# Expert-ordered rows, early loads of half of them, and a scan whose inputs and sums change engine

## What was changed

There are three parts. First, in the first mixer of the first half (c == 0) VectorE makes the products du * B itself. TensorE sums the states of the first two of three channel blocks by matrix multiplications with the identity into PSUM. The first low part of the weights on GpSimd waits until that mixer's y is there.

Second, the two rows of a token are ordered by expert number and no longer by score: row 0 belongs to the lower-numbered expert. The scores are swapped to match, and their computation is moved from the router to the start of the expert loop.

Third, for the second half the kernel computes how many scatters experts 0 to 6 need, waits for these alone and reads all row 0s, 18 tiles of 128 x 512, into buffers of their own. The row 1s are read after the last scatter. The stores of the second half's images move from ScalarE's queue to GpSimd's.

```diff
+HELD = 12
+        low_stores = sb("low_stores", [P, 2], i32)
+        held_too = sb("held_too", [P, TL - HELD - GRING, CH], f32, comb)
+        held = sb("held", [P, HELD, CH], f32, held_rows)
...
 sync:
+            rows = y_dram[1][0:2 * HALF].rearrange("(k t p) c -> k p t c", k=2, p=P)
+            sp.wait_ge(low_counted, 1)
+            sp.wait_ge(scored, 2)
...
+            low = [sp.value_load(low_stores[0:1, r:r + 1], min_val=16, max_val=16 * NM) for r in range(2)]
+            for r in range(2):
+                sp.wait_ge(y_stored[r], low[r])
+            for t in range(0, HELD, 4):
+                sp.dma_start(held[:, t:t + 4, :], rows[0, :, t:t + 4, :]).then_inc(held_loaded, 16)
+            sp.wait_ge(gt_ready, TL)
+            sp.dma_start(g12[:, :, 0, :], rows[0, :, HELD:HELD + GRING, :]).then_inc(held_loaded, 16)
+            sp.dma_start(held_too[:, :, :], rows[0, :, HELD + GRING:TL, :]).then_inc(held_loaded, 16)
             for r in range(2):
                 sp.wait_ge(y_stored[r], y_stores(1, r))
             for t in range(TL):
                 n = TL + t
                 if t >= GRING:
                     sp.wait_ge(gt_ready, n - GRING + 1)
-                sp.dma_start(g12[:, n % GRING, :, :], y_by_tile[t]).then_inc(g_loaded[n % GRING], 16)
+                sp.dma_start(g12[:, n % GRING, 1, :], rows[1, :, t, :]).then_inc(g_loaded[n % GRING], 16)
 gpsimd:
-                for j in range(JC):
+                for j in range(JC if c else 0):
                     for part in range(2):      # du * B
...
+                    if r == 0:
+                        pool.wait_ge(y_ready, 1)   # low_parts
...
+            for b in range(IB):
+                pool.wait_ge(f_added, TL + -(-S * (b + 1) // P))
+                pool.dma_start(out[IB + b].rearrange("(k p) s -> p k s", p=P), X[:, :, image_of(1, b)])\
+                    .then_inc(stored_last, 16)
 tensor, mixer:
+                if c == 0:
+                    for j in range(JC - 1):
+                        for part in range(2):
+                            yield step(20 + 5 * j + part)
+                            pe.wait_ge(weighted, c * 2 * JC + 2 * j + part + 1)
+                            for n in range(part * NS // 2, (part + 1) * NS // 2):
+                                last = pe.matmul(PS[:, 5, j * TT:(j + 1) * TT], ident, a1[:, j % 2, n, :],
+                                                 start=n == 0, stop=n == NS - 1)
+                            last.then_inc(yr_ready, 1)
 scalar, combine:
+                    if h:
+                        act.wait_ge(held_loaded, 16 * (HELD // 4 + 2))
+                        low = (held[:, t, :] if t < HELD else g12[:, t - HELD, 0, :] if t < HELD + GRING else
+                               held_too[:, t - HELD - GRING, :])
-                    while (stores + 1) * S <= (t - 1) * P:
+                    while h == 0 and (stores + 1) * S <= (t - 1) * P:
 vector, mixer:
+                def inputs(j, part):
+                    if j + part == 0:
+                        v.wait_ge(du_ready, c + 1)
+                    if j:
+                        v.wait_ge(scanned, c * 2 * JC + 2 * (j - 1) + part + 1)
+                    ns = halves[part]
+                    v.tensor_tensor(db[:, ns, :], du[:, j:j + 1, :].broadcast_to((P, NS // 2, TT)), Bb[:, ns, :],
+                                    ALU.mult).then_inc(db_ready, 1)
-                order = [(scan, 0), (weigh, 0), (scan, 1), (total, 0), (weigh, 1), (scan, 2), (total, 1), (weigh, 2),
-                         (total, 2)]
+                order = [(inputs, 0), (scan, 0), (inputs, 1), (weigh, 0), (scan, 1), (inputs, 2), (weigh, 1), (scan, 2),
+                         (weigh, 2), (total, 2)] if c == 0 else [...]
 vector, router:
+                link(v.tensor_tensor(Q["sw"], Q["k1"], Q["k"], ALU.is_lt))
+                link(v.tensor_tensor(Q["lo"], Q["k1"], Q["k"], ALU.max))
+                link(v.tensor_tensor(A["oh1"], by_expert(w8), by_tile(Q["lo"]), ALU.is_equal))
+                link(v.tensor_tensor(A["oh2"], A["O"], A["oh1"], ALU.subtract))
-                link(v.tensor_tensor(score[:, h, 0, :], Q["m1"], Q["den"], ALU.mult))
-                link(v.tensor_tensor(score[:, h, 1, :], Q["m2"], Q["den"], ALU.mult))
```

More of the change, by code:

```diff
@@ L277, in metaformer @@
         names = ("log", "e", "p", "oh1", "oh2", "t", "O", "pe")
-        q18 = {n: sb("q_" + n, [P, TL], f32, route) for n in ("mx", "sm", "rs", "m1", "m2", "k", "den", "pf")}
+        q18 = {n: sb("q_" + n, [P, TL], f32, route) for n in ("mx", "sm", "rs", "m1", "m2", "k", "den", "pf", "k1", "sw", "lo")}
         scT = {n: sb("s_" + n, [P, E1, TL], f32, route) for n in ("tot", "inc", "exc", "cmp", "mask")}
@@ L286, in metaformer @@
         route.close()
+        held_rows = ExitStack()
+        held = sb("held", [P, HELD, CH], f32, held_rows)
+        held_rows.close()
         w8 = rout[:, 0:E1]
@@ L347, in metaformer @@
         gs_ready, gt_ready = sem("gs_ready"), sem("gt_ready")
-        f_ready, f_added, stored = sem("f_ready"), sem("f_added"), sem("stored")
+        low_counted, held_loaded, scored = sem("low_counted"), sem("held_loaded"), sem("scored")
+        f_ready, f_added, stored, stored_last = sem("f_ready"), sem("f_added"), sem("stored"), sem("stored_last")
         def tile_of(h, t):
@@ L511, in _ @@
                 down_there(n)
+            rows = y_dram[1][0:2 * HALF].rearrange("(k t p) c -> k p t c", k=2, p=P)
+            sp.wait_ge(low_counted, 1)
+            sp.wait_ge(scored, 2)
+            for g in range(XNR // LG):
+                sp.wait_ge(xn_stored[g], 2 * 16 * NLG // (XNR // LG))
+            low = [sp.value_load(low_stores[0:1, r:r + 1], min_val=16, max_val=16 * NM) for r in range(2)]
[6 more added lines that the diff above has]
+            sp.dma_start(held_too[:, :, :], rows[0, :, HELD + GRING:TL, :]).then_inc(held_loaded, 16)
             for r in range(2):
                 sp.wait_ge(y_stored[r], y_stores(1, r))
-            y_by_tile = y_dram[1][0:2 * HALF].rearrange("(k t p) c -> t p k c", k=2, p=P)
             for t in range(TL):
@@ L519, in _ @@
                     sp.wait_ge(gt_ready, n - GRING + 1)
-                else:
-                    sp.wait_ge(gt_ready, TL)
-                sp.dma_start(g12[:, n % GRING, :, :], y_by_tile[t]).then_inc(g_loaded[n % GRING], 16)
-            sp.wait_ge(stored, 16 * B)
+                sp.dma_start(g12[:, n % GRING, 1, :], rows[1, :, t, :]).then_inc(g_loaded[n % GRING], 16)
+            sp.wait_ge(stored, 16 * IB)
+            sp.wait_ge(stored_last, 16 * IB)
         @block.gpsimd
@@ L999, in patch @@
                     act.wait_ge(target_ready, 1)
+                    act.wait_ge(scored, 1)
                     for g in range(XNR // LG):
@@ L1056, in mixer @@
                             act.wait_ge(a1_zero, c + 1)
-                        if j == 2 and part == 0:
+                        if j == 2 and c == 0:
+                            act.wait_ge(yr_ready, 2 * (j - 2) + part + 1)
+                        elif j == 2 and part == 0:
                             act.wait_ge(yr_ready, c * 2 * JC + 2 * (j - 1))
@@ L1245, in combine @@
                         load_rows(t + GRING - 1)
-                    act.wait_ge(g_loaded[n % GRING], 16 * (n // GRING + 1))
+                    if t == 0:
+                        act.wait_ge(scored, h + 1)
+                    if h:
+                        act.wait_ge(held_loaded, 16 * (HELD // 4 + 2))
+                        low = (held[:, t, :] if t < HELD else g12[:, t - HELD, 0, :] if t < HELD + GRING else
+                               held_too[:, t - HELD - GRING, :])
+                    else:
+                        act.wait_ge(g_loaded[n % GRING], 16 * (n // GRING + 1))
+                        low = g12[:, n % GRING, 0, :]
                     if n >= 2:
                         act.wait_ge(gt_ready, n - 1)
-                    act.activation(gs[:, n % 2, :], g12[:, n % GRING, 0, :], ACT.Copy, scale=score[:, h, 0, t:t + 1])\
+                    act.activation(gs[:, n % 2, :], low, ACT.Copy, scale=score[:, h, 0, t:t + 1])\
                         .then_inc(gs_ready, 1)
-                    while (stores + 1) * S <= (t - 1) * P:
+                    while h == 0 and (stores + 1) * S <= (t - 1) * P:
                         yield from store(h, stores, at + 4 * t + 3)
                         stores += 1
-                while stores < IB:
+                while h == 0 and stores < IB:
                     yield from store(h, stores, at + 4 * TL + 8)
@@ L1404, in mixer @@
                 tokens = [slice(part * TT // 2, (part + 1) * TT // 2) for part in range(2)]
+                def inputs(j, part):
[6 more added lines that the diff above has]
+                                    ALU.mult).then_inc(db_ready, 1)
                 def scan(j, part):
-                    if j >= 2 and part == 0:
+                    if j >= 2 and c == 0:
```

(50 more changed lines are left out.)

## The program it belongs to

```python
x = x + L0_conv(_ln_c(x), ...)        # mixer of layer 0
t = _to_tokens(x)                      # (16, 288, 512)
t = t + L0_ffn(_ln_t(t), gate_up_proj, down_proj)
...
# mixer: pool to 3x3 tokens, layer norm, in_W, depthwise conv, silu, then a scan over 9 tokens
delta = softplus(dlt @ dt_W + dt_b)
def step(state, inp):
    u_l, d_l, B_l, C_l = inp
    k1 = A[None] * state + B_l[:, None, :] * u_l[:, :, None]
    state = state + d_l[:, :, None] * k1
    y_l = jnp.einsum('bdn,bn->bd', state, C_l)
    return (state, y_l)
y = (ys + u * D_param) * silu(z)
out_tok = y @ out_W                    # upsampled bilinearly to 24 x 12
# feed-forward of layer 0: token i goes to expert i % 4, silu(gate) * up, down
# feed-forward of layer 1: each token goes to its best 2 of 8 experts
probs = softmax(hs @ router_gate.T)
topk_scores, topk_idx = top_k(probs, 2)
topk_scores = topk_scores / sum(topk_scores)
out[token] += score * expert_down(silu(gate) * up)   # for both experts of the token
```

## Baseline

| | before |
|---|---|
| time, median of 3 | 1248.44 us (1244.89 to 1253.18) |
| the profiled execution: its time, its span | 1251.55 us, 1249.4 us |
| busy: PE, DVE, ACT, POOL | 83%, 59%, 38%, 31% |
| first mixer's multiply du * B on POOL starts | 73.38 us |
| first matmul with out_W (L728) starts | 102.20 us |
| first POOL low part of the weights (L581) starts | 91.96 us |
| first feed-forward matmul (L637) starts | 141.66 us |
| last scatter to y_dram (L604) is issued | 1203.6 us |
| reads of the rows of the second half (L522) | 1206.37 us to 1236.15 us |
| last stores of images are issued | 1244.42 us |

### Its profile

How to read it: one execution, slowest core, us unless ns; L and a number is a source line. 1 busy time by engine, 2 the same in 40 slices (tenths; PEclk the granted TensorE clock), 3 DMA queues, 4 the chain that set the end, 5 groups by cost and what they waited for, 6 DMA issues and landing times. The chain is left out here.

```text
span 1249.4 us, 17948 instructions
## 1 busy us (share of the span) xinstructions
PE 1041.8 (83%) x5852; PEld 873.9 (70%) x5852; DVE 735.8 (59%) x1378; ACT 475.4 (38%) x987; POOL 389.6 (31%) x302
## 2 busy tenths in 40 slices
PE   6825788689888997797798998799769999999964
PEld 3513688679887787686786667667657888888842
DVE  5777767977565569876674433765347344443325
ACT  3361136413223236224503335634452344443322
POOL 1144236434531114221212232622231443333310
PEclk9966788889888998999789999999888999999975
DMA  9317248666785377665553557543661689986349
GB/s 286 134 42 244 78 142 288 209 228 215 253 288 183 131 259 262 215 221 202 197 208 138 178 174 250 186 144 123 215 225 62 213 330 349 366 296 239 104 154 342
DMA packets 96357, 261.58 MB, mean 209 GB/s; under 512 B 9945, under 2 KB 50873, under 8 KB 80401
## 3 DMA queue, kind: packets, MB, share of 16 engines
q1 hardware_dynamic: 54680, 147.44, 33.2%
q10 hardware_dynamic: 27832, 67.91, 16.2%
q0 software_dynamic: 13760, 45.10, 10.3%
HBM read 168.59 MB, written 91.82 MB: 208 GB/s over the span
## 5 line engine op out<-in xcount | busy, mean ns | idle before, releaser
L637 PE MATMUL ps<-sb_xnH,sb_ring 128*128 128x288 f32 x512 | 169.5, 331 | 35.8 <-DMA sb_ring<-w_dram 16.6
L581 POOL TENSOR_TENSOR sb_ring<-sb_raw,sb_ring 128x1024 fp32r<-128x1024 f32 x48 | 125.8, 2629 | 234.1 <-ACT sb_ring L1133 234.1
L921 PE MATMUL ps<-sb_w,sb_xtH 128*128 x344 | 154.8, 450 | 14.2 <-DVE sb_hh L1736 12.2
L604 POOL DMA_INDIRECT y_dram<-sb_ysb,sb_target x86 | 87.0, 1011 | 245.1 <-ACT sb_ysb L1223 228.3
L638 PE MATMUL ps<-sb_xnH,sb_ring 128*128 128x288 f32 x512 | 160.1, 313 | 0.0
L639 PE MATMUL ps<-sb_xnL,sb_ring 128*128 128x288 f32 x512 | 159.5, 312 | 0.0
L1729 DVE TENSOR_TENSOR sb_xtL<-ps,sb_xtH 128x512 fp32r<-128x512 f32 x86 | 59.4, 691 | 145.5 <-ACT sb_xtH L1203 139.9
L923 PE MATMUL ps<-sb_w,sb_xtH 128*128 x344 | 140.3, 408 | 0.0
L922 PE MATMUL ps<-sb_w,sb_xtL 128*128 x344 | 139.4, 405 | 0.0
L637 PEld LDWEIGHTS ps<-sb_xnH,sb_ring 128*128 128x128 f32 x512 | 105.3, 206 | 42.6 <-DMA sb_ring<-w_dram 18.0
L595 POOL DMA_INDIRECT sb_xs<-xn_dram,sb_source x86 | 88.1, 1024 | 67.4 <-DVE sb_source L1648 35.8
(11 more groups left out here) (221 smaller groups left out, 2301.8 us busy)
## 6 DMA issues: line engine op xcount, KB each, us to landing
w_dram<-sb_ring SPq DMA_DIRECT2D x48, 1024.0 KB, 6.6
sb_w<-w_dram SPq DMA_DIRECT2D x48, 1024.0 KB
sb_ring<-w_dram ACTq DMA_DIRECT2D x24, 1024.0 KB, 6.3
sb_raw<-in_w_ffn SPq DMA_DIRECT2D x24, 512.0 KB, 4.4
sb_raw<-in_w_ffn SPq DMA_DIRECT2D x48, 256.0 KB, 4.4
sb_X<-in_x SPq DMA_DIRECT2D x16, 576.0 KB, 8.8
xn_dram<-sb_XN ACTq DMA_DIRECT2D x18, 512.0 KB, 6.7
sb_g<-y_dram ACTq DMA_DIRECT2D x18, 512.0 KB
```

Source lines behind the costliest of these rows:

```text
L581: pool.tensor_tensor(to[:, 1, :], raw[:, r % 2, :], to[:, 0, :].bitcast(f32), ALU.subtract)\
L604: pool.indirect_dma_start(y_dram[h], bass.IndirectOffsetOnAxis(ap=target[:, h, m:m + 1], axis=0), ysb[:, r, :], None).then_inc(y_stored[r] ...
L637: pe.matmul(out_ap, w[0], xh, start=start, stop=False)
L921: pe.matmul(PS[:, 1, :], xtH[:, i % 2, k, :], wh, start=k == 0, stop=False)
```

## A guess before measuring

Two exposed stretches on the path to the end, the first mixer (VectorE) and the reading back (DMA, with VectorE's combining about equal), gave 1248.4 - 5 - 11 = 1232.4 us, taken as 1233, range 1226 to 1241.

## Timing with the edit

New time over old: 0.9904, so faster.

| | before | after |
|---|---|---|
| time, median of 8 runs each | 1249.3 us (1244.89 to 1253.18) | 1237.53 us (1234.36 to 1242.75) |
| ratio to before, 95% interval | | 0.9904 (0.988 to 0.9928) |
| the profiled execution: its time, its span | 1251.55 us, 1249.4 us | 1234.36 us, 1232.5 us |
| first out_W matmul of the first mixer | 102.2 us | 97.6 us |
| first feed-forward matmul | 141.7 us | 140.0 us |

The change made the kernel 12 us faster. The prediction's sum had 16 us, and its forecast of 1233 us was 15 us under the 1248.4 us known then. The measured ratio of 0.9904 lies on the line between "faster by over 1%", which had been given a chance of 0.73, and "within 1%", which had 0.25.

What follows compares the result with a forecast made beforehand.

Steps and rivals of the forecast that it cites:

- The prediction's sum: Whole kernel: 5 us less in the first mixer and 11 less at the end, 1248.4 - 5 - 11 = 1232.4 us.
- the term for the last store: End of the kernel: 3 to 4 us for the last store, within an end of 32 us.
- the predicted gain of the end: Reading back after the last expert: 32 us instead of 43, so 11 us less.
- a shorter stretch by bytes: Reading back: 4.72 MB of row 0s read early, the remaining 9.44 MB needing 24 us at 398 GB/s.
- the prediction's 1.43 (0.75 + 0.68): Reading back: VectorE's combining takes 0.75 + 0.68 us for each of 18 tiles, about 24 us in all.
- The room beside the last expert: During the last expert: DMA engines only 0.14 busy, so the 4.72 MB of row 0s fit in there.
- The fear that they would hold back the last expert's scatters by 5 us: Last expert, part of the strongest opposing case, 1253 us: early reads delay its scatters by 5 us; slower by over 1%: 0.02.
- The first mixer was forecast at 5 us: First mixer, from B's landing to y: VectorE alone takes about 23.5 us against 28.8, 5 us less.
- the sum of its steps: First mixer, VectorE alone: products 5.2, scans 7.8, weightings 5.2, remaining sum 2.3, end of y about 2.3: 22.8 us.
- TensorE's sums: First mixer: the sums moved to TensorE fall where it idles; no time was charged for them.
- The 1.74 us that the prediction took for two weightings alone: First mixer: two multiplications take VectorE 1.74 us alone, against 3.76 beside GpSimd; basis of 5.2 us for six.
- the shift carries through whole: First mixer to feed-forward part, which began at 141.66 us: later low part costs nothing, so the 5 us reach the end.

## Looking back

### Why the prediction was right in direction and a third too large

The measured outcome, 1249.3 to 1237.5 us, lies inside the predicted range of 1226 to 1241 us and has two causes. The larger is the end of the kernel: it took 43.0 us from the first read behind the last scatter and takes 35.9 us now. The smaller is the first mixer. Without the mixer's part the change brought 8.9 us by its ratio of 0.9929 (7.2 us by the stages of the trace); the mixer's part alone brought 4.2 us (0.9966).

**The step that failed is the term for the last store.** The prediction took 3 to 4 us for it and only remarked that stores issued by software may trail a little. From VectorE's last addition to the end it was 3.7 us before and 7.7 us after, because the stores were moved to GpSimd's queue. Of the 7.7 us, 4 are a rest in which no engine and no DMA works; in two other kernels with all of these stores on GpSimd's queue this rest was 3.7 us. With the last two of the eight stores issued by ScalarE and nothing else changed, the end behind the last addition took 3.8 us, the rest in it 0.9 us, and the kernel took 1227.9 us, ratio 0.9843 (0.9801 to 0.9885). These 4 us make up the difference between the predicted gain of the end, 11 us, and the one found, 7.1 us. The Trainium skill, page DMA: Bandwidth & Descriptors, gives in its section "Specifications" a first-byte latency of about 1 us for DMAs from GpSimd and 0.6 us for those from SyncE or ScalarE; the measured 4 us lie at the other end of a transfer, behind its last byte, and no run here shows the first-byte figures.

**The gain of the reading had the right size for a half-wrong reason, which is luck.** Predicted was a shorter stretch by bytes: half of 9.44 MB read early, the DMA engines being full. The stretch from the first read behind the last scatter to VectorE's last addition did fall from 39.3 to 28.2 us. But with the early reads kept and all stores put back on ScalarE it was 34.8 us, so the bytes brought 4.5 us. The other 6.6 us came, once the bytes were halved, from something the prediction did not name: ScalarE no longer waits in its own program for VectorE's additions before it issues a store and makes the next scaled copy. In the kernel with all stores back on ScalarE VectorE lost 1.27 us to it at each of six images, and so it did in the kernel before, where the DMA engines were full as well. Moving the stores with all rows still read late was not tried, so what the move is worth by itself is open. The kernel after runs mostly at VectorE's own pace, 1.26 us a tile, with waits for rows of 1.0, 1.0 and 0.4 us; the prediction's 1.43 (0.75 + 0.68) was a little more than that pace, since the two steps overlap.

**The room beside the last expert was read rightly.** The early reads raised the traffic there from 53 to 388 GB/s, and TensorE was busy for all of those 10 us. The fear that they would hold back the last expert's scatters by 5 us did not come true: from the last gate matmul to the first read behind the last scatter it was 11.1 us before and after.

**The first mixer was forecast at 5 us and gave about 4, by errors that partly cancel.** VectorE alone was faster than the sum of its steps had it: two products took 1.43 us, so six cost 4.3 and not 5.2, and six weightings likewise. The 1.74 us that the prediction took for two weightings alone, from 86.90 us on, still overlapped a product on GpSimd that ended at 87.36 us. Against that, TensorE's sums were not free: ScalarE had to wait for them with the decay factors of the third channel block, and VectorE stood idle for 1.82 us in all traces with this part. In sum the first out_W matmul came up to 6.9 us earlier (95.2 to 95.4 us in three traces against 102.2 before; 97.6 in the trace of the kernel after, where VectorE's first product began at 75.45 us, 2.2 to 2.3 us later than in those three). The prediction's claim that the shift carries through whole then failed: the way to the first feed-forward matmul grew from 39.5 to 42.4 us in the kernel after, for the most part because the low parts of the weights now fall elsewhere, so that the first feed-forward matmul came 3.1 to 4.1 us earlier in those three traces and 1.7 us in that of the kernel after. A step of 9 elements per partition waited for one of them and took 1.69 us (1.79 in the kernel with the mixer's part alone) instead of 0.17. Without the wait that moves the low parts it took 0.17 us again, while two weightings took 5.66 us instead of 1.40 beside them, and the ratio was 0.9905 against 0.9904, both known to 0.2 to 0.4%. By the traces the wait still leaves 2 to 3 us (feed-forward part at 140.6 us without it, 137.6 to 138.6 with it in three kernels); the ratios can't show that. The Trainium skill, page GPSIMD Engine Reference, section "Specifications", says that VectorE and GpSimd share SBUF interfaces and contend when a VectorE instruction has two SBUF inputs or runs in a 2-port mode; the weightings, with two such inputs, agree with it here (5.66 against 1.40 us). Of the 2.9 us that the way grew, another 1.2 us went where 32 transposes ahead of the feed-forward part took 6.42 us instead of 5.20. TensorE's granted clock was 0.50 in the stretch 136 to 138 us, 0.63 from 138 to 140 and 1.00 from 140 to 142 in the kernel after (1.2 and 2.4 GHz are the two levels). The transposes now begin 2.9 us earlier, at 133.9 us, but the clock rises hardly earlier than before (0.55 from 138 to 140, 1.00 from 140 to 142), so more of them run at the low level. Why it rises when it does was not tried.

**Ordering the rows by expert costs nothing.** Alone it measured 0.9993 (0.9971 to 1.0016). It is what makes the early reads possible and is otherwise free.

**The middle of the two traces misleads.** They differ by 7.5 us in the expert loop, 533.7 against 526.2 us. The loop took 527.0 to 529.4 us in all six other kernels, among them one with only the first mixer changed. The 533.7 us belong to that one execution, not to the change.

What stays open: which step fills the 4 us of rest after software-issued stores. It is there when the last stores are GpSimd's and gone when they are ScalarE's, though six earlier ones still are GpSimd's; whether it is a late completion signal or GpSimd's way to end its program was not tried.

### What to carry to other kernels

Ask of every engine in a draining stretch not only how long it works but what it waits for in its own program: an in-order queue that issues stores between compute steps hands each wait for data on to the next step. If stores are moved to another queue, look at who issues the very last ones; here, by the traces, GpSimd was the right place for the first six and the wrong one for the last two. And compare stages across several traces before a difference in an untouched stage is believed.

### What the runs showed of the hardware that was not expected

- After the last image store issued by GpSimd the DMA engines were idle from 1228.5 us to the end of the span at 1232.5 us. In the two other kernels with GpSimd's stores last it was 3.7 us. Where ScalarE issued the last stores it was 0.9 us (in the kernel before and in the one with the last two stores by ScalarE).
- A VectorE step on 9 elements per partition took 0.17 us alone and 1.69, 1.79, 1.89 and 2.35 us (four kernels) when it was issued during a GpSimd subtraction; it ended when GpSimd's did, within 0.03 us. Additions with one input in PSUM kept their 0.7 us beside the same GpSimd work.
- Sums over states by matrix multiplication with float32 operands took 13.93 us for 64 matmuls of 72 columns at the granted clock of 0.50, longer in all than VectorE's own reductions of the same two channel blocks (2.27 us each). They ran beside VectorE, and by the trace VectorE was rid of 4.5 us of work and stood idle for 1.82 us behind them; the sums alone were not tried.
